# Counting the first edge list ahead of the second, with the second list's sort in between, and signalling output rows as they are summed

### Which function is being tuned?

```python
# first graph layer: list 1
a = leaky_relu(a1[src] + a2[dst]); ex = exp(a - segment_max(a, dst)[dst])
att = ex / segment_sum(ex, dst)[dst]
edge = mlp([h[src], h[dst]]); msg = mlp([h[src], edge]) * att[:, None]
x = x + (segment_sum(msg, dst) + h)               # h = layernorm(x)
# feed-forward layers: 32, 4, 8 experts and one dense layer
y = sum(gate[:, e] * (act(h @ W1[e] + b1[e]) @ W2[e] + b2[e])); x = x + y
# second graph layer (GCN, three times) ends in
x = x + relu(A @ t + b)
```

### What was edited?

List 1 is counted first, straight after the check that it lies in the usual order. The 13 rounds of list 2's sort and the decoding go between the groups of list 1's tiles on VectorE. The projection of the tables follows list 1's counting on TensorE, and the split of the tables goes between the groups of list 2, as do the scores' row, the mask and the row maximum over C1. C2 is copied out half by ScalarE, half by VectorE. The first graph layer's row tiles 0 to 3 are finished inside the message loop. The bias matmuls open a feed-forward layer's sum, and its rows are signalled in pairs by the last hidden tile; the outputs of the two GCN layers are signalled and finished in the same way. A square root of one column is placed on ScalarE ahead of the seven copies at the end of the messages.

```diff
 # TensorE
-            pe.wait_ge(S["table_in"], 16)
-            project("table", [PS[0:P, 4, 16 * j:16 * j + 14] for j in range(J)], S["table_ready"])
...
+            clear(range(7))
+            usual_sum(1)
             flag = pe.value_load(is_usual[:, 0:1], min_val=0, max_val=1)
...
+            usual_sum(2)
+            none_left = pe.value_load(is_usual[:, 1:2], min_val=0, max_val=1)
+            pe.wait_ge(S["table_in"], 16)
+            project("table", [PS[0:P, 7, 16 * j:16 * j + 14] for j in range(J)], S["table_ready"])
+            pe.wait_ge(S["counts_out"], 2)
+            clear(range(7))
...
+            for r, near in enumerate(NEAR2):
+                with pe.Fori(2 * r, 2 * r + 2) as i:
+                    for u in range(4):
+                        count2(4 * i + u, u, near)
+                if r == 2:
+                    pe.wait_ge(S["tables_split"], 1)
+                    a1_row(range(4))
+                if r == 3:
+                    pe.wait_ge(S["a1_sb"], 1)
+                    a1_row(range(4, 5))
+            pe.wait_ge(S["counts_out"], 4)
...
+                def bias():
+                    for j in range(J):
+                        lhs = gateT[0:E, j * P:j * P + P] if n < 3 else ones_row[:, 0:P]
+                        mm(yv(j), lhs, b2[0:E, n, :], start=j % 2 == 0, stop=False, skip_group_check=True)
...
+                def down(i, u, last):
...
+                        if last and j in (1, 3):
+                            ins.then_inc(S["y_ready"], 1)
...
-                for j in range(J):
-                    lhs = gateT[0:E, j * P:j * P + P] if n < 3 else ones_row[:, 0:P]
-                    ins = mm(yv(j), lhs, b2[0:E, n, :], start=False, stop=True, skip_group_check=True)
-                ins.then_inc(S["y_ready"], 1)
...
-                    ins.then_inc(S["last_psum"], 1)
+                        if j in (1, 3, 4):
+                            ins.then_inc(S["last_psum"], 1)
 # VectorE
+            SORT = [(0, 2), (2, 4), (4, 6), (6, 8), (8, 9), (9, 10), (10, 11), (11, 12), (12, 13)]
+            def sort_part(n):
...
+                if n < len(SORT):
+                    for r in range(*SORT[n]):
+                        made(v.max(out=top[:, 8 * r:8 * r + 8], in_=key))
+                        made(v.match_replace(out=key, in_to_replace=top[:, 8 * r:8 * r + 8], in_values=key, imm_value=-1.0))
+                    return
+                decode(id2, top, made)
...
+            with dve.If(in_order > 0):
+                for m in range(J):
+                    t0 = m * TILES_PER_NODE_TILE
+                    if m > 0:
+                        sort_part(2 * m - 1)
...
+                    sort_part(2 * m if m < J - 1 else 8)
+                    if m == J - 1:
+                        sort_part(9)
...
+            def finish_nodes(m):
...
+                made(v.tensor_scalar(s5a[:, m:m + 1], PS[0:P, m, 256:257], 0.5, None, ALU.max))
+                made(v.reciprocal(s5a[:, m:m + 1], s5a[:, m:m + 1]))
+                made(v.scalar_tensor_tensor(out=XN[:, m, :], in0=PS[0:P, m, 0:D], scalar=s5a[:, m:m + 1],
+                                            in1=XN[:, m, :], op0=ALU.mult, op1=ALU.add))
+                made(v.tensor_tensor(X[:, m, :], X[:, m, :], XN[:, m, :], ALU.add))
+                made(v.bn_stats(stats[:, m, :], X[:, m, :]))
...
+                    if m > 0:
+                        dve.wait_ge(S["msg_used"], 8 * per * m + SEAM)
+                        finish_nodes(m - 1)
...
-            dve.wait_ge(S["last_psum"], 1)
             for j in range(J):
-                ins = v.tensor_tensor(XN[:, j, :], yv(j), row("gcn_b2"), ALU.add)
+                dve.wait_ge(S["last_psum"], 1 + j // 2)
+                link(v.tensor_tensor(XN[:, j, :], yv(j), row("gcn_b2"), ALU.add))
+                link(v.scalar_tensor_tensor(out=X[:, j, :], in0=XN[:, j, :], scalar=0.0, in1=X[:, j, :], op0=ALU.max,
+                                            op1=ALU.add))
+                ins = v.bn_stats(stats[:, j, :], X[:, j, :])
             link(ins)
-            link(v.scalar_tensor_tensor(out=X[:], in0=XN[:], scalar=0.0, in1=X[:], op0=ALU.max, op1=ALU.add))
 # ScalarE
+            s.activation(std[:, 0:1], ones_col[0:P, :], ACT.Sqrt)
             for g in range(7):
                 act.wait_ge(S["ct_psum"], g + 1)
```

More of the change, by code:

```diff
@@ L155, in gnn_ffn_program @@
         GS = in_AH[:, 0:10 * NT1].rearrange("p (t c) -> p t c", c=10)
+        a1s = in_AH[:, 0:N]
         h1 = in_AH[:, 1600:2240].rearrange("p (t c) -> p t c", c=4)
@@ L393, in _ @@
             tri = big[0:P, 0, :]
-            pool.wait_ge(S["y_ready"], 3)
+            pool.wait_ge(S["y_used"], FFN_BASE[3])
             g.memset(tri, 1.0).then_inc(S["tri_ready"], 1)
@@ L412, in layernorm @@
                 s.copy(blocks(XT[:, 0, :]), wide(0)).then_inc(S["xt_sb"], 1)
[L414 to L417, removed]
             layernorm(0)
@@ L433, in fourth_onehot @@
                 if not first:
-                    act.wait_ge(S["onehot_used"], TOP + 4 * i)
+                    act.wait_ge(S["onehot_used"], 4 * i)
                 s.activation(onehot[0:P, 3, 0, 0:N], gap16[:, u, :], ACT.Relu, scale=-1.0, bias=ones_col[0:P, :]
                              ).then_inc(S["onehot_act"], 1)
+            act.wait_ge(S["consts"], 14)
+            act.wait_ge(S["usual_ready"], 1)
             fourth_onehot(0, 0, True)
@@ L441, in _ @@
                 fourth_onehot(2 * i + 1, 1, False)
-            act.wait_ge(S["onehot_used"], TOP + NT1)
+            act.wait_ge(S["onehot_used"], NT1)
             s.copy(C1[:, 0:3, 0:500], PS[0:P, 0:3, 0:500])
             s.copy(C1[:, 0:4, 500:625], PS[0:P, 5, 0:500].rearrange("p (m c) -> p m c", m=4)).then_inc(S["counts_out"], 1)
+            act.wait_ge(S["fold_var"], 1)
+            s.activation(foldS, foldS, ACT.Sqrt).then_inc(S["fold_std"], 1)
+            act.wait_ge(S["onehot_used"], NT1 + TOP)
+            s.copy(C2[:, 0:3, 0:500], PS[0:P, 0:3, 0:500])
+            s.copy(C2[:, 0:4, 500:625], PS[0:P, 5, 0:500].rearrange("p (m c) -> p m c", m=4)).then_inc(S["counts_out"], 1)
             def cast_ids(t, u, first):
@@ L764, in count @@
                 t = 4 * i + u
-                pe.wait_ge(S["onehot_ready"], TOP + t + 1)
+                pe.wait_ge(S["onehot_ready"], t + 1)
                 if u == 3:
@@ L775, in count, with usual_sum @@
                 ins.then_inc(S["onehot_used"], 1)
[L777 to L780, removed]
+            pe.wait_ge(S["consts"], 14)
+            def usual_sum(k):
+                pe.wait_ge(S["usual_ready"], k)
+                mm(PS[0:1, 7, 0:2], ones_col[:], usual[:], start=True, stop=True).then_inc(S["usual_psum"], 1)
+                pe.wait_ge(S["usual_known"], k)
+            clear(range(7))
+            usual_sum(1)
             flag = pe.value_load(is_usual[:, 0:1], min_val=0, max_val=1)
-            none_left = pe.value_load(is_usual[:, 1:2], min_val=0, max_val=1)
-            clear(range(7))
             def count2(t, u, near, ready="onehot_ready", used="onehot_used"):
-                pe.wait_ge(S[ready], t + 1)
+                pe.wait_ge(S[ready], t + 1 + (NT1 if ready == "onehot_ready" else 0))
                 n0, n1 = near
@@ L800, in count2 @@
                 ins.then_inc(S[used], 1)
[L801 to L810, removed]
             with pe.If(flag > 0):
@@ L825, in _, with a1_row @@
                         count(i, u, range(J))
-            pe.wait_ge(S["counts_out"], 3)
-            spread(0, lambda j: TAB[:, j, 4:5].to_broadcast([P, P]), P, S["a1_row"])
+            usual_sum(2)
[4 more added lines that the diff above has]
+            clear(range(7))
+            with pe.If(none_left < 1):
+                with pe.Fori(0, NREST // 4) as i:
+                    for u in range(4):
+                        count2(4 * i + u, u, (0, N), "rest_onehot", "rest_used")
+            def a1_row(js):
+                for j in js:
+                    ins = mm(PS[0:P, 7, (j % 4) * P:(j % 4) * P + P], TAB[:, j, 4:5].to_broadcast([P, P]), idn,
+                             start=True, stop=True)
+                ins.then_inc(S["a1_row"], 1)
+            for r, near in enumerate(NEAR2):
+                with pe.Fori(2 * r, 2 * r + 2) as i:
+                    for u in range(4):
+                        count2(4 * i + u, u, near)
[6 more added lines that the diff above has]
+            pe.wait_ge(S["counts_out"], 4)
             def id_rows(t, u, first):
@@ L841, in _ @@
             id_rows(1, 1, True)
-            pe.wait_ge(S["tables_split"], 1)
+            pe.wait_ge(S["tables_split"], 2)
             def gather(i, nodes):
@@ L1075, in down @@
                         ins = mm(yv(j), src[:, u % 2, j * P:j * P + P], wtile[:, u, 256:512],
-                                 start=first and j % 2 == 0, stop=False, skip_group_check=True)
+                                 start=False, stop=last, skip_group_check=True)
+                        if last and j in (1, 3):
```

(195 more changed lines are left out.)

13 lines of the change are left out of this document (4 added, 9 removed).

### What does the profiler show before the change?

One profiled execution on the slowest core, in us unless ns is written; L12 is line 12 of the kernel. 1 busy time (PEld: TensorE's weight loads), 2 busy tenths in 40 slices (PEclk: granted clock), 3 DMA queues, 4 the chain that ended last, 5 costly groups with the idle time before them and its releaser, 6 DMA issues.

```text
span 1197.9 us, 16435 instructions
## 1 busy us (share of the span) xinstructions
PE 989.8 (83%) x5215; PEld 693.1 (58%) x5215; DVE 651.0 (54%) x1780; ACT 390.3 (33%) x595; POOL 23.2 (2%) x40
## 2 busy tenths in 40 slices
PE   2599898898887999799886687987686399999586
PEld 2588554454335767677655536765355277777365
DVE  6778798898647777640213863134862631111460
ACT  0000588676543344211200332116742221111011
POOL 5000000000000000000000000000000000000100
PEclk9999899899898999799897799987887699999778
DMA  8000000000000000011000000210000002222001
GB/s 259 19 1 1 1 1 1 1 1 2 1 1 1 1 1 1 2 53 61 27 1 1 0 1 27 62 53 1 1 1 0 1 27 62 61 61 66 4 18 39
DMA packets 13760, 27.53 MB, mean 23 GB/s; under 512 B 1540, under 2 KB 3808, under 8 KB 13320
## 3 DMA queue, kind: packets, MB, share of 16 engines
q1 hardware_dynamic: 13704, 26.78, 7.4%
HBM read 26.13 MB, written 0.64 MB: 22 GB/s over the span
## 4 chain that ended last, share of the span: by engine, by line
PE 70%; DVE 18%; ACT 5%; issue 4%; DMA 1%; DVEq 0%; SPq 0%; ACTq 0%
PE PS L1075 13%; PE PS L1049 13%; PE PS L966 6%; PE PS L793 5%; PE PS L855 4%; PE PS L1136 2%; PE PS L747 2%; PE PS L770 2%; PE PS L741 2%; PE PS L1251 2%; PE PS L955 2%; PE PS L904 2%; PE PS L836 1%; PE PS L892 1%; PE PS L1147 1%
## 5 line engine op out<-in xcount | busy, mean ns | idle before, releaser
L1049 PE MATMUL PS<-XT,wtile 128*128 128x500 f32 (+1 forms) x576 | 170.6, 441 | 0.8 <-ACT gateT_ids L718 0.8
L1075 PE MATMUL PS<-wtile,hid_all 128*125 128x256 f32 x720 | 167.7, 381 | 4.3 <-DVE hid_all L1747 3.7
L1049 PEld LDWEIGHTS PS<-XT,wtile 128*128 128x128 f32 x576 | 100.5, 197 | 74.1 <-issue 69.3
L1075 PEld LDWEIGHTS PS<-wtile,hid_all 128*125 128x125 f32 x720 | 129.7, 188 | 23.2 <-DVE big L1733 4.0
L558 ACT ACTIVATE hid_all<-PS,cols 128x625 f32<-128x625 f32 x72 | 56.2, 783 | 254.5 <-PE PS L1049 188.0
L1747 DVE TENSOR_TENSOR hid_all<-hid_all,big 128x625 f32<-128x625 f32 x48 | 38.8, 811 | 155.7 <-ACT hid_all L558 155.6
L966 PE MATMUL PS<-big 125*125 125x257 f32 x384 | 106.2, 387 | 0.0
L793 PE MATMUL PS<-hid_all 128*125 128x176 bf16 (+11 forms) x520 | 79.0, 299 | 8.2 <-DVE hid_all L1484 8.1
L793 PEld LDWEIGHTS PS<-hid_all 128*125 128x125 bf16 x520 | 66.4, 145 | 16.9 <-DVE hid_all L1484 9.5
L1587 DVE TENSOR_SCALAR big<-big,node_id 125x500 bf16<-125x500 f16 x248 | 67.9, 345 | 7.7 <-PE PS L855 6.8
L1447 DVE TENSOR_SCALAR hid_all<-node_iota,id 125x125 bf16<-125x125 f16 (+2 forms) x280 | 65.8, 311 | 8.8 <-PE PS L773 6.9
(11 more groups left out here) (388 smaller groups left out, 1506.5 us busy)
## 6 DMA issues: line engine op xcount, KB each, us to landing
wtile<-in_wffn SPq DMA_DIRECT2D x72, 256.0 KB, 2.5
rows<-in_rows SPq DMA_DIRECT2D x1, 1728.5 KB, 16.1
wmat<-in_wmat SPq DMA_DIRECT2D x1, 1483.0 KB, 14.1
rows<-in_rows SPq DMA_DIRECT2D x1, 1300.0 KB, 16.0
X<-in_x SPq DMA_DIRECT2D x1, 625.0 KB
out_x<-X SPq DMA_DIRECT2D x1, 625.0 KB
wout<-in_wout SPq DMA_DIRECT2D x1, 512.0 KB, 17.1
big<-in_idxrow SPq DMA_DIRECT2D x2, 156.2 KB
```

Of the source, the lines that this page charges most:

```text
L1049: ins = mm(wide(2 * (u % 2))[:, c0:c1, :], wtile[:, u, h * 128:h * 128 + 128], XT[:, h, c0 * P:c1 * P], start=(h == 0), stop=(h == 1 and n ...
L1075: ins = mm(yv(j), src[:, u % 2, j * P:j * P + P], wtile[:, u, 256:512], start=first and j % 2 == 0, stop=False, skip_group_check=True)
```

### How long did it take before?

| | us |
|---|---|
| measured, median of three | 1198.88 (1197.13 to 1199.36) |
| the profiled execution, its own time | 1199.65 |
| span in the profile | 1197.9 |
| sort of list 2, 13 rounds, on VectorE | 19.28 to 32.1 |
| decoding the sorted keys and what follows from them | 32.1 to 35.7 |
| tables split for the gathers, on VectorE | 35.6 to 37.8 |
| list 2: first matmul to last | 42.56 to 129.9 |
| list 1: first matmul to last | 135.5 to 205.1 |
| first gather matmul | 215.64 |
| messages of list 1's edges end | 482.74 |
| the end of the last feed-forward layer's matmuls | 1188.5 |

### What did the forecast say?

List 1 was taken as bound by VectorE and ScalarE together, the sublayers' ends as serial chains. About 1 us from the front and 15 from the ends, net of 3 for finishing nodes, led to 1183 us, range 1175 to 1193.

### Did it help?

Change in run time: +0.83%.

The changed kernel takes 1209.93 us, median of five runs (1206.67 to 1212.52), against 1198.88 (1197.13 to 1200.33) for the kernel before: 1.0083 times, 95% interval 1.0059 to 1.0108. It is slower by about 11 us, where 16 us less was forecast.

The account below looks back on a forecast made before the run.

Parts of the forecast that it names:

- the new front: Everything up to the first gather: the earlier start was to gain about 1 us in all.
- The front's terms as written: Front: 16.4 us leave the head, about 14 return as stalls, 5 go behind list 2, about 4 and some 5 lost.
- strongest rival: Front: sort breaks the ring, list 2 pays insertions in full, 17 us or more lost, kernel 1202; slower had chance 0.05.
- the price of the pieces put into list 2: List 2's groups: split, two round trips, mask and maximum cost some 5 us; wide groups, bound by TensorE, hide most.
- List 1 and the sort: Sort and decoding, 16.4 us, move onto VectorE in list 1; about 14 were expected back as stalls.
- The switch between the lists: Between the lists: table projection (4.35) and a second flag, about 4 us more than the switch of before.
- the chain to the gathers: Behind list 2: only copy, ids' rows and their one-hots remain, about 5.6 us, so 5 us go.
- Finishing row tiles in the message loop: Message loop: finishing nodes inside the messages was to cost back about 3 us.
- The ends: Sublayer ends, serial chains called sure: pairs 5.4, bias 4.6, GCN's end 3.9, last GCN's 2.8, ScalarE piece 1.28 us.
- the bias: Feed-forward ends: 2.36 us each moves into waits of 1 to 1.8 at the start of three layers, gaining 4.6.
- the last GCN's end: End of the last GCN layer: the changed end was to give 2.8 us.

### Why was the prediction wrong?

The forecast was 1183 us, within 1175 to 1193; measured were 1209.93. The main cause is the new front. With everything in front put back and the rest of the change kept, the kernel took 1192.72 us, so the front costs about 17 us; it was expected to gain 1. The changed kernel's first gather matmul came at 229.47 us instead of 215.64. The profiled span is 10.3 us longer, where 16 us less was forecast. Of these 26 us list 2 makes up 10.5, the ends of the sublayers 6.5, the message loop 3.7 and list 1 3.5. The front's terms as written (16.4 less 14, and 5 gained, 4 and 5 lost) even make a loss of 1.6 us; the gain of about 1 comes out only with the 2.2 us of the tables' split, which left the head of the kernel too.

The forecast had named this outcome as its strongest rival (the sort breaks the ring, list 2 pays every insertion in full, the front loses 17 us or more) and gave "slower" a chance of 0.05. The front did lose what the rival said, and list 2 paid more than in full: VectorE had 8.5 us more to do there, and list 2 took 15.5 more. The kernel was 8 us above the rival's 1202, since the loop and the ends fell short as well.

**The step that failed: the price of the pieces put into list 2.** The forecast gave split, round trips, mask and maximum "some 5 us in list 2's groups" and let the wide groups, which TensorE bounds, hide most. Measured, list 2 grew by 15.5 us, from 87.3 to 102.8. The round trips were named, but what they do to the ring was not priced. The scores' row (the first score of every node, spread over all rows for the row maximum) goes from TensorE to VectorE in two parts: TensorE forms a part after a group's matmuls, VectorE copies it, and only then writes the next group's one-hot tiles. So the ring is drained first. At the first trip TensorE waited 1.29 us for the next tiles. At the second VectorE had waited 3.59 us and TensorE then 4.27, for the copy and for four operations that fold the batch norms, which had been hidden by filled tiles (0.57 us of waiting at the same place before):

```profile
157.13 0.29 DVE L1574 COPY AH<-PS 125x125 f32<-125x125 f32 x1 [3.59 <-PE PS L833]
...
161.36 2.08 PE L794 MATMUL PS<-hid_all 128*125 128x436 bf16 x5 [4.27 <-DVE hid_all L1547]
```

The matmuls behind it ran at a granted clock of 0.62, 20 of them in 6.22 us; with the row left out, the same 20 took 3.91 at a clock of 1.00. Leaving the row out, with VectorE as busy as in the changed kernel, brought list 2 to 93.0 us and the kernel to 1200.81; putting row, mask and maximum behind list 2 brought list 2 to 88.9 and the kernel to 1199.36. So the two trips cost 9.8 us and the other pieces, mask and maximum above all, 4.1, for 5.7 us saved behind list 2. The remaining 1.6 are near the 1.51 us in which TensorE waits where the tables are split.

That the clock fell to 0.62 behind a wait of 4.27 us agrees with the Trainium skill, "TensorE: Matmul & The Clock Gate", section "What's actually happening", by which a gate sets the clock by how busy the array has been.

**List 1 and the sort: foreseen in kind.** Of the sort's and decoding's 16.4 us, 14 were expected back as stalls. List 1 grew by 17.5 us, from 69.7 to 87.2, while the first matmul of the first counted list came 16.7 us earlier: nothing was gained. With the whole sort in one piece ahead of list 1 the kernel took 1204.66 us, about 5 less, and list 1 68.1. VectorE, busy for 64.2 of the 69.7 us before and for 82.1 of the 87.2 after, had no room for moved work. The switch between the lists cost 2.8 us more, where 4 was expected, and the chain to the gathers fell by 5.2, as expected.

**Finishing row tiles in the message loop: mis-sized.** A cost of 3 us was expected; the loop grew by 6.7. With the tiles finished together behind it the loop was 5.4 us shorter and the kernel took 1203.15 us, 6.8 less. A tile's five operations, 1.80 us from the first to the end of the last, follow straight on 1.41 of other work that already stood between the messages. VectorE also makes every second message, so TensorE's waits for messages rose from 4.3 us to 8.8. First these waits before and after, then VectorE's order of work in the changed kernel:

```profile
PE PS L955 <- DVE big L1696: 4.3, 6, 1.2
...
PE PS L972 <- DVE big L1752: 8.8, 7, 2.8
```

```profile
426.73 0.69 DVE L1713 TENSOR_TENSOR XT<-wmat,rows 128x512 f32<-128x512 f32 x1
427.45 0.69 DVE L1714 TENSOR_REDUCE wscore<-XT 128x8 f32<-128x512 f32 x1
428.17 0.16 DVE L1763 TENSOR_SCALAR s5a<-PS 125x1 f32<-125x1 f32 x1
428.36 0.16 DVE L1764 RECIPROCAL s5a<-s5a 125x1 f32<-125x1 f32 x1
428.56 0.48 DVE L1765 SCALAR_TENSOR_TENSOR XN<-PS,s5a,XN 125x256 f32<-125x256 f32 x1
429.08 0.42 DVE L1767 TENSOR_TENSOR X<-X,XN 125x256 f32<-125x256 f32 x1
429.54 0.43 DVE L1768 BATCH_NORM_STATS2 stats<-X 125x6 f32<-125x256 f32 x1
```

TensorE stands still for 1.71 us until the next message, at 430.80. Behind the loop the same work costs nothing more, since another chain there is as long. With all tiles finished there, the layer norm's first matmul came 8.36 us after the loop's end (499.11 to 507.47); with four of five finished in the loop it came 8.64 after it (504.55 to 513.19), since the turning of the list 2 matrix and ScalarE's copies of it then led the chain.

**The ends: right, but too large.** 18 us were counted; from the end of the messages to the end of the span the gain was 11.5, and with only the ends changed the kernel took 1187.26 us, for a gain of 0.85% (0.56 to 1.13). That this lies inside the forecast's range is luck: the forecast was for the whole change. The term that was mis-sized is the bias, which was said to move into waits and give 4.6 us. It gave about 0.4: the four layers' starts, to the end of the first hidden tile's product, grew by 1.1, 3.1, 1.4 and 3.4 us, against 2.36 no longer spent at each end. In the second feed-forward layer the bias starts when VectorE's last copy of the gates ends, so it fills only the 0.96 us that the first hidden tile's product takes, not the 1.8 counted. Then 2.42 us are on the chain, and the first hidden tile's matmuls took 3.99 us at a clock of 0.59, where they had taken 2.39 at 1.00. From the graph layer norm ahead of that layer to the next one nothing was gained (157.2 us in both). In the last feed-forward layer, too, the bias is on the chain, and the eight matmuls behind it ran at 0.57. At the last GCN's end the rows saved time, but the aggregation ahead of it ran at 0.75 and took 7.39 us instead of 5.59 at 1.00. Both falls come with the changed ends and not with the new front: with only the ends changed the aggregation took 7.42 us, and the four microseconds behind the second layer's bias ran at 0.74 and 0.50. Why the clock is lower there was not tested.

### What carries over to other kernels?

Work moved between the tiles of a pipeline was hidden here only where the engine that does it was not the pacer and the ring stayed filled through it; ask how many tiles lie ready when the inserted piece begins. A round trip between the two engines of the ring empties it: here two trips cost 9.8 us, though the copies themselves are short. Test the parts of a compound change one by one: the ends alone were worth about 10 us and were buried under a front and a loop that cost 17 and 7.

### What did the runs show of the hardware?

A stop of TensorE also costs time in the matmuls behind it. After a stop of 4.27 us the granted clock was 0.62 for the next 6.24 us, a mean between the lower level, 1.2 GHz (0.5), and the full 2.4 (1.0), which cost 2.3 us over the same matmuls at 1.00 (6.22 less 3.91). A fall also came without a stop directly ahead: behind the 2.42 us of bias matmuls, which ran at 0.97 after a wait of 0.90 us, the next 4.0 us were granted 0.59. What brings this fall was not tested.

```profile
747.46:749.88 2.42, 2.42 (x11) 1.81 (x11) 1.51 (x2) 0.00 (x0) 0.00 (x0) 0.97 0.00 0
749.88:753.88 4.00, 4.00 (x12) 3.27 (x12) 0.00 (x0) 0.00 (x0) 0.00 (x0) 0.59 0.00 0
```
